# The context product of the attention turned round: split probabilities stationary, values moving

**Profiler page.** How to read it: one execution, slowest core, us unless ns; L and a number is a source line. 1 busy time by engine, 2 the same in 40 slices (tenths; PEclk the granted TensorE clock), 3 DMA queues, 4 the chain that set the end, 5 groups by cost and what they waited for, 6 DMA issues and landing times.

```text
span 3176.2 us, 44712 instructions
## 1 busy us (share of the span) xinstructions
PE 3003.0 (95%) x15376; PEld 1566.1 (49%) x15376; DVE 1969.1 (62%) x3474; ACT 993.8 (31%) x1782; POOL 772.0 (24%) x1193
## 2 busy tenths in 40 slices
PE   3799999999999769999999999999999999999999
PEld 3456666566566534444444444444444444444444
DVE  7666776776666556656555656655655665665565
ACT  3465656656555511111111111111111111111112
POOL 3254544444444211201111111110210210120110
PEclk8899999999999979999999999999999999999999
DMA  3333323232323220010010010010010010000002
GB/s 132 100 95 85 105 82 107 80 106 74 107 85 96 87 100 0 0 41 0 0 41 1 0 40 1 0 40 2 0 40 1 0 40 1 0 6 35 0 0 93
DMA packets 93150, 144.68 MB, mean 46 GB/s; under 512 B 6352, under 2 KB 54480, under 8 KB 92880
## 3 DMA queue, kind: packets, MB, share of 16 engines
q1 hardware_dynamic: 93008, 142.64, 14.6%
HBM read 100.67 MB, written 41.94 MB: 45 GB/s over the span
## 4 chain that ended last, share of the span: by engine, by line
PE 63%; issue 0%; DVE 0%; DVEq 0%; ACT 0%; ACTq 0%
PE bank L76 21%; PE bank L77 21%; PE bank L78 21%; DVE x_all L1307 0%; PE bank L1183 0%; DVEq L1090 0%; ACT yT L1210 0%; DVE acc L1233 0%; DVEq L1302 0%; DVEq L1307 0%; ACT silu_t L1195 0%; ACTq L1200 0%; DVEq L1304 0%; ACT L1193 0%; ACTq L1210 0%
## 5 line engine op out<-in xcount | busy, mean ns | idle before, releaser
L1220 DVE SCALAR_TENSOR_TENSOR mid<-bank,mid_scale,silu_t 128x512 f32<-128x512 f32 x512 | 384.1, 750 | 781.2 <-PE bank L78 781.2
L1191 ACT ACTIVATE silu_t<-bank,g_unscale 128x512 f32<-128x512 f32 x512 | 352.6, 689 | 1644.9 <-PE bank L78 1644.9
L743 DVE TENSOR_REDUCE row_max<-bank 128x1 f32<-128x128 f32 (+3 forms) x512 | 227.7, 485 | 300.9 <-PE bank L628 298.8
L76 PE MATMUL bank<-hT_hi,w_even 128*128 (+1 forms) x1024 | 390.2, 381 | 14.9 <-ACT silu_t L1195 8.3
L1225 DVE TENSOR_TENSOR mid_lo<-mid,mid_hi 128x512 f16<-128x512 f32 x512 | 384.1, 750 | 17.6
L77 PE MATMUL bank<-hT_lo,w_even 128*128 (+1 forms) x1024 | 390.2, 381 | 0.0
L78 PE MATMUL bank<-hT_hi,w_even 128*128 (+1 forms) x1024 | 390.1, 381 | 0.0
L76 PE MATMUL bank<-hT_hi,w_odd 128*128 (+1 forms) x1024 | 388.1, 379 | 0.0
L77 PE MATMUL bank<-hT_lo,w_odd 128*128 (+1 forms) x1024 | 388.1, 379 | 0.0
L78 PE MATMUL bank<-hT_hi,w_odd 128*128 (+1 forms) x1024 | 388.1, 379 | 0.0
L657 PE MATMUL bank<-p,v 128*128 128x512 f32 (+3 forms) x1024 | 310.8, 447 | 12.9 <-POOL p L1016 12.9
(11 more groups left out here) (175 smaller groups left out, 4726.6 us busy)
## 6 DMA issues: line engine op xcount, KB each, us to landing
rows<-qk_split SPq DMA_DIRECT2D x64, 512.0 KB, 3.0
w_even<-rows SPq DMA_DIRECT2D x128, 256.0 KB, 4.4
w_even<-rows SPq DMA_DIRECT2D x128, 128.0 KB, 2.6
w_f<-wg SPq DMA_DIRECT2D x10, 1024.0 KB, 5.0
w_f<-wu SPq DMA_DIRECT2D x10, 1024.0 KB, 7.1
w_f<-wd SPq DMA_DIRECT2D x10, 1024.0 KB, 9.6
x_all<-x SPq DMA_DIRECT2D x8, 512.0 KB, 9.0
x_t<-x SPq DMA_DIRECT2D x8, 512.0 KB, 5.9
```

The costliest lines, as they stand in the source:

```text
L76: nc.tensor.matmul(out, s[0], m[0], start=first, stop=False)
L743: nc.vector.tensor_reduce(row_max[:, h % 2, qt:qt + 1], bank[qt % 2][:, 0:(qt + 1) * P], AX.X, ALU.max).then_inc(max_done, 1)
L1191: nc.scalar.activation(silu_t[:, j % RING], g_bank[j % 2][:], ACT.Silu, scale=g_unscale[:, p:p + 1]).then_inc(silu_done, 1)
L1220: nc.vector.scalar_tensor_tensor(mid32[:, j % 2], u_bank[j % 2][:], mid_scale[:, p:p + 1], silu_t[:, j % RING], ALU.mult, ALU.mult).then_i ...
```

**Timings so far.**

- time, median of three executions: 3179.26 us (3177.77 to 3180.86)
- the profiled execution: 3177.96 us, span 3176.2 us, mean granted clock 0.979
- TensorE matmul busy: 3003.0 us (95%)
- TensorE weight loads: 1566.1 us (49%), beside the matmuls
- VectorE busy: 1969.1 us (62%)
- ScalarE busy: 993.8 us (31%)
- GpSimd busy: 772.0 us (24%)
- 900 to 1200 us: TensorE busy 248.72, VectorE 184.41, ScalarE 136.42, GpSimd 95.16 us
- 1200 to 1300 us: TensorE 100.00, VectorE 62.91, ScalarE 17.48, GpSimd 22.76 us

**Task.**

```python
mod = (silu(c) @ wmod)                       # sa, ca, ga, sb, cb, gb; |ga|, |gb| >= 0.25
h = layernorm(x) * (1 + ca) + sa
q, k, v = (h @ wqkv), 16 heads of 64         # rope on q and k
probs = softmax(q @ k.T / 8 + causal)        # for each of 8 batches and 16 heads, 512 x 512
ctx = probs @ v                              # 512 x 64 a head
x = x + ga * (ctx @ wo)
h = layernorm(x) * (1 + cb) + sb
x = x + gb * sum over 8 experts of (silu(h @ wg) * (h @ wu)) @ wd     # 256 -> 1024 -> 256
```

**Patch.** The context product has the operands exchanged. The stationary operand is now a 128 x 128 block of the exponents, for each pair of key tile and query tile at or below the diagonal (ten a head), and the moving one is the head's 64 values, with a column of ones behind the high half; the context comes out with the query rows on the partitions, 65 columns for each of four query tiles. The exponents and the values are split into float16 halves, so that there are three passes, 30 matmuls a head. ScalarE makes the high half of the exponents, GpSimd the low half. VectorE takes the reciprocal of the sums directly and scales the rows; every second head, TensorE transposes the 512 x 128 context by four float32 transposes into a bank, of which ScalarE takes the high half and VectorE the low half. The four diagonal blocks of the exponents lie together, so that one instruction masks them, and the transposed scores are made in that order. The context product of a head comes at the end of the next head's part of the queue, behind the projection, and its scaling one head later than before.

```diff
--- before.py
+++ after.py
...
-WOFF = [0, 512, 896, 1152]
+ROFF = [512, 896, 1152]
 PW = 1280
+VW = D + 2
...
-            v32 = sb(st, "v32", [P, 2, TT * HG, P])
+            v_hi = sb(st, "v_hi", [P, 2, TT * HG, VW], F16)
+            v_lo = sb(st, "v_lo", [P, 2, TT * HG, D], F16)
...
             p32 = sb(st, "p32", [P, 2, PW])
-            recip = sb(st, "recip", [P, S])
-            ctx32 = sb(st, "ctx32", [P, S])
+            p_hi = sb(st, "p_hi", [P, 2, PW], F16)
+            p_lo = sb(st, "p_lo", [P, 2, PW], F16)
+            inv_sum = sb(st, "inv_sum", [P, 2, TT, 1])
+            ctx_rows = sb(st, "ctx_rows", [P, TT, P])
...
+            def row_scores(qt):
+                if qt < 2:
+                    return bank[1][:, qt * P:(2 * qt + 1) * P]
+                return bank[qt - 2][:, 0:(qt + 1) * P]
+            def block_at(kt, qt):
+                return kt * P if kt == qt else ROFF[kt] + (qt - kt - 1) * P
...
                     def scores_qk(b, h, qt):
                         par, i = (h // HG) % 2, h % HG
+                        hh = H * b + h
                         if i == 0 and qt == 0:
                             pe.wait_ge(q_stacked, STACK * (G * b + h // HG + 1))
                             pe.wait_ge(k_stacked, STACK * (G * b + h // HG + 1))
-                        ready(pe, max_done, TT * (H * b + h) + qt - 1)
-                        nc.tensor.matmul(bank[qt % 2][:, 0:(qt + 1) * P], q_stack[:, par, i, 0, qt * P:(qt + 1) * P],
+                        if qt == 0:
+                            ready(pe, max_done, TT * hh)
+                        if qt == 2:
+                            ready(pe, ctx_split, CC * b + (h - 3) // 2)
+                        if qt == 3:
+                            pe.wait_ge(max_done, TT * hh + 2)
+                        to = row_scores(qt)
+                        nc.tensor.matmul(to, q_stack[:, par, i, 0, qt * P:(qt + 1) * P],
                                          k_stack[:, par, i, 0:(qt + 1) * P], start=True, stop=False)
-                        nc.tensor.matmul(bank[qt % 2][:, qt * P:(qt + 1) * P], ident_unit[:], max_mask[:],
+                        nc.tensor.matmul(to[:, qt * P:], ident_unit[:], max_mask[:],
                                          start=False, stop=True).then_inc(s_full, 1)
-                    def scores_kq(b, h, kt):
+                    def scores_kq(b, h):
                         par, i = (h // HG) % 2, h % HG
                         hh = H * b + h
-                        at = 2 * P if kt == 3 else 0
-                        to = bank[2 + min(kt, 2)][:, at:at + S - kt * P]
-                        rows = slice(kt * P, (kt + 1) * P)
-                        if kt < 3:
-                            ready(pe, exp_done, 3 * (hh - 1) + kt + 1)
-                        if kt == 0:
-                            pe.wait_ge(diag_done, hh + 1)
-                        nc.tensor.matmul(to, k_stack[:, par, i, rows], q_stack[:, par, i, 0, kt * P:], start=True, stop=False)
-                        nc.tensor.matmul(to, k_stack[:, par, i, rows], q_stack[:, par, i, 1, kt * P:], start=False, stop=False)
-                        last = nc.tensor.matmul(to, ones15[:], neg_max[:, h % 2, kt * P:], start=False, stop=True)
-                        if kt != 2:
-                            last.then_inc(st_full, 1)
+                        pe.wait_ge(diag_done, hh + 1)
+                        ready(pe, exp_done, 3 * (hh - 1) + 1)
+                        for kt in range(TT):
+                            rows = slice(kt * P, (kt + 1) * P)
+                            for part in range(2):
+                                nc.tensor.matmul(bank[2][:, rows], k_stack[:, par, i, rows], q_stack[:, par, i, part, rows],
+                                                 start=kt == 0 and part == 0, stop=False)
+                        nc.tensor.matmul(bank[2][:], ones15[:], neg_max[:, h % 2, :], start=False, stop=True).then_inc(st_full, 1)
+                        for kt in range(TT - 1):
+                            rows = slice(kt * P, (kt + 1) * P)
+                            later = slice((kt + 1) * P, S)
+                            to = bank[3][:, 0:3 * P] if kt == 0 else bank[4][:, ROFF[kt] - ROFF[1]:ROFF[kt] - ROFF[1] + (3 - kt) * P]
+                            if kt < 2:
+                                ready(pe, exp_done, 3 * (hh - 1) + 2 + kt)
+                            for part in range(2):
+                                nc.tensor.matmul(to, k_stack[:, par, i, rows], q_stack[:, par, i, part, later],
+                                                 start=part == 0, stop=False)
+                            last = nc.tensor.matmul(to, ones15[:], neg_max[:, h % 2, later], start=False, stop=True)
+                            if kt != 1:
+                                last.then_inc(st_full, 1)
                     def context(b, h):
                         par, i = (h // HG) % 2, h % HG
                         hh = H * b + h
-                        pe.wait_ge(mask_done, hh + 1)
+                        pe.wait_ge(p_hi_done, 2 * hh + 2)
+                        pe.wait_ge(p_lo_done, hh + 1)
                         if i == 0:
                             pe.wait_ge(pair_free, values_turn(b, h // HG) + 1)
                         ready(pe, ctx_done, hh)
                         for kt in range(TT):
-                            last = nc.tensor.matmul(bank[5][:, kt * P:], v32[:, par, kt * HG + i, :],
-                                                    p32[:, h % 2, WOFF[kt]:WOFF[kt] + S - kt * P],
-                                                    start=kt == 0, stop=kt == TT - 1)
+                            vh, vl = v_hi[:, par, kt * HG + i, 0:D + 1], v_lo[:, par, kt * HG + i, :]
+                            for p_part, values, first in ((p_hi, vh, True), (p_hi, vl, False), (p_lo, vh, False)):
+                                for qt in range(kt, TT):
+                                    at = block_at(kt, qt)
+                                    last = nc.tensor.matmul(bank[5][:, qt * VW:qt * VW + values.shape[1]], p_part[:, h % 2, at:at + P],
+                                                            values, start=first and qt == 0,
+                                                           stop=kt == TT - 1 and p_part is p_lo)
                         last.then_inc(pv_full, 1)
+                    def context_columns(b, h, t):
+                        pe.wait_ge(ctx_done, H * b + h + 1)
+                        pe.wait_ge(max_done, t)
+                        for tt in range(TT):
+                            last = nc.tensor.transpose(bank[0][:, tt * P:(tt + 1) * P], ctx_rows[:, tt, :], ident32[:])
+                        last.then_inc(ct_full, 1)
                     def output(b, half, t):
@@ -688,10 +727,7 @@
                             if more:
                                 scores_qk(b, h + 1, 0)
                                 scores_qk(b, h + 1, 1)
-                            for kt in range(TT):
-                                scores_kq(b, h, kt)
-                            if not first or h >= 1:
-                                context(*before(b, h))
+                            scores_kq(b, h)
                             if more:
                                 scores_qk(b, h + 1, 2)
                                 scores_qk(b, h + 1, 3)
@@ -703,6 +739,10 @@
                                 output(b - 1, g, turn(b, h))
                             elif not first and g == 2:
                                 transposes(b - 1, turn(b, h))
+                            if not first or h >= 1:
+                                context(*earlier(b, h, 1))
+                            if h % 2 == 1 and (not first or h >= 3):
+                                context_columns(*earlier(b, h, 2), TT * (H * b + h + 1) + 3 if more else TT * H * B)
                     for t, (n, what) in enumerate(((0, Q), (0, K), (0, V), (1, Q), (1, K))):
                         proj(0, n, what, ahead_banks[t], t - 3)
@@ -724,9 +764,10 @@
                         return last
                     pe.wait_ge(pair_free, turn(B, 0))
+                    context(B - 1, H - 1)
                     pe.wait_ge(ctx_split, CC * B - 1)
-                    context(B - 1, H - 1)
                     last_output(0, range(CC - 1))
+                    context_columns(B - 1, H - 1, TT * H * B)
                     last_output(1, range(CC - 1))
...
                         for qt in tiles:
-                            dve.wait_ge(s_full, TT * hh + qt + 1)
-                            nc.vector.tensor_reduce(row_max[:, h % 2, qt:qt + 1], bank[qt % 2][:, 0:(qt + 1) * P], AX.X,
+                            dve.wait_ge(s_full, TT * hh + max(qt, 1) + 1)
+                            nc.vector.tensor_reduce(row_max[:, h % 2, qt:qt + 1], row_scores(qt), AX.X,
                                                     ALU.max).then_inc(max_done, 1)
...
```

(127 more changed lines are left out.)

**Estimate beforehand.** The prediction took TensorE to bound the attention stage: 3179 us, less 82 us of TensorE work saved over 128 heads, plus 45 us of waits from GpSimd's bursts, gives 3142 us, range 3070 to 3205.

**After the run.** Slower: a run takes 1.1% more time than it did.

The changed kernel takes 3218.23 us (median of 4, 3215.42 to 3218.96) against 3180.06 us of the kernel before in the same comparison: ratio 1.0108, 95% interval 1.0096 to 1.0120. It is slower by 38 us. The forecast was 3142 us.

What follows compares the result with a forecast made beforehand.

Steps and rivals of the forecast that it cites:

- VectorE loses work and stays off the path: Attention stage: VectorE gets less to do and does not hold up TensorE; no time was put on it.
- The narrow matmuls: Context product on TensorE: 30 float16 matmuls of 64 or 65 columns take 1.3 us a head, replacing 2.21 us.
- The transposes: Context on TensorE: four float32 transposes per two heads add 0.27 us a head.
- The gain: TensorE in attention: net 0.64 us a head saved, 82 us over 128 heads.
- bursts of GpSimd: Attention: uneven GpSimd work delays ScalarE's queue and TensorE's next scores, 1.4 us every four heads, 45 us in all.
- The load itself: GpSimd in attention: 1,280 subtractions add 2.7 us a head, making 6.3 us a head.
- way to a slower kernel: Attention: matmuls at 0.055 us gain only 37 us, GpSimd's bursts cost 80 us, ending at 3222 us; slower had 0.23.
- 7.7 us a head: Attention stage before the change: TensorE's claimed busy time per head, from 284.9 us busy in 300 us with 39 heads.

**Why the prediction was wrong.**

**The main cause.** The change puts the context product and, every second head, the transposes between the end of a projection and the scores from which VectorE takes its next maxima. VectorE's queue has those maxima ahead of the rotary products that free the projection's two banks. So VectorE stood idle for 2.35 us, 1.3 of them with the projection ready, and TensorE then waited 1.1 to 1.6 us before the next projection, 38.1 us in 600, where the kernel before had no such wait. With only VectorE's order turned round (rotary products first), the changed kernel fell from 3218.2 to 3148.1 us. The same turn in the kernel before left it where it was (ratio 1.002), and the old float32 product put in the new place, with its scaling one head later as in the change, made that kernel 79 us slower. VectorE needs 3.0 us from the first maxima to the last rotary product (686.03 to 689.04). In the kernel before, TensorE had 4.8 us of work between the first scores and its next need of the banks (692.98 to 697.75), 2.2 of them the context product; in the kernel after it had 2.3 (685.83 to 688.13). That these 2.2 us of cover kept the order harmless before is worked out from these times, and fits the run with the order turned in the kernel before.

**"VectorE loses work and stays off the path": this step failed.** It has less work, 1923.8 us against 1969.1, and it is what TensorE now waits for. The forecast counted VectorE's busy time and did not ask when its input would come. Its sum had no term for the new place of the context product.

**The narrow matmuls: mis-sized, on the safe side.** The forecast took 1.3 us for 30 of them, between 0.83 by columns alone and 1.65 at the pitch of 128-column matmuls. They took 0.90, that is 0.030 us each. The transposes took 0.235 us a head where 0.27 was put. The gain was thus 1.075 us a head, 138 us over 128 heads instead of 82, and 176 us were given back, where the forecast had 45. The Trainium skill, page "TensorE: Matmul & The Clock Gate", section "Wait — 56ns, not 53.3ns?", gives columns over 2.4 GHz plus 2.5 ns at the fast clock; the estimate by it for 65 columns is 29.6 ns, and the trace agrees.

**GpSimd: near the right size, by luck.** The forecast put 45 us on bursts of GpSimd that hold up ScalarE's queue and so TensorE's scores. With the low half of the exponents left constant the kernel took 3183.5 us, 35 us less. But in the changed kernel none of TensorE's named waits between 300 and 900 us ended with ScalarE or GpSimd, and the waits for the rotary products stayed (40.9 us in 600). What changed is that VectorE's operations between SBUF tensors got shorter: the normalisation's mean fell from 1264 to 719 ns, the cast's from 1059 to 429. A middle batch lost 2.4 us of TensorE's idle time and, by the same working as below, 1.7 us of the lower clock's cost. That the shorter operations brought both is likely, and not shown apart. The load itself was put too high, at 6.3 us a head; it was 5.9 (211.2 us for 36 heads), for one mask instruction took the place of four. With this load gone the kernel is level with the one before; with VectorE's order turned it is 1.05% faster. The order is the larger of the two by a factor of two. Both together were not tried, so whether the gains add is open.

**Two numbers that came near by luck.** The forecast's way to a slower kernel ended at 3222 us, 4 us from the measured time. It rested on the narrow matmuls at 0.055 us, which took 0.030, and on 80 us for GpSimd's bursts. And the changed kernel with VectorE's order turned took 3148 us, near the forecast of 3142, with a gain of 138 us instead of 82 and much more waiting (15.7 us idle in a middle batch, 5.8 in the kernel before). The 7.7 us a head that the forecast called TensorE's busy time is the length of a head (300 us for 39); it was busy for 7.3. Nothing in the sum hangs on it.

**The clock: missing from the forecast.** Value projections that followed the longest wait ran at the lower level, 1.2 GHz: these are the starts of the kernel after behind a wait of 5.33 us, and those of the kernel before behind one of 1.91.

```profile
734.67 0.37 PE L77 MATMUL bank<-w_f,hT_hi 128*128 128x256 f16 x1 [5.33 <-DVE hT_lo L873]
735.26 0.42 PE L77 MATMUL bank<-w_f,hT_hi 128*128 128x256 f16 x1
...
739.51 0.28 PE L688 MATMUL bank<-v_hi,p_hi 128*128 128x65 f16 x4
```

```profile
708.56 0.27 PE L76 MATMUL bank<-w_f,hT_hi 128*128 128x256 f16 x1 [1.91 <-DVE hT_lo L835]
708.89 0.27 PE L76 MATMUL bank<-w_f,hT_hi 128*128 128x256 f16 x1
...
711.18 0.22 PE L625 MATMUL bank<-w_even 128*128 128x128 f16 x1
```

The same 24 matmuls take 4.84 us instead of 2.62. The granted clock was at half speed for 89.1 us between 300 and 900 us (17.1 before), in about three stretches a batch (one before). Work at half speed takes twice as long, so half of TensorE's busy time within them is what the clock cost: 7.3 us in a middle batch against 1.9. Why it fell in just these stretches is open.

**The account of a batch.** All numbers are means of the six middle batches. TensorE's work falls by 17.2 us. Its idle time rises from 5.8 to 23.5 us, by 17.7 (busy 119.4 of 125.2 us before, 108.8 of 132.3 after). The lower clock adds 5.4. That makes 5.9 us more, and 7.1 were measured, 43 us in all; 1.2 us a batch stay unplaced. The first batch adds 1.6 us, and the start and what follows the last batch's first scores take back 3.6, which gives the 40.6 us between the spans of the two profiled executions. The idle time is 8.7 us for the rotary products before a projection, 5.2 for the modulated input (1.4 before), 4.4 for the scaled rows, 1.9 for the rotary products before the transposes (1.9 before), and the rest small. The turned order tests the first of these: the idle time falls to 15.7 us and the clock's cost to 5.2. The waits for the modulated input and the scaled rows are of the kinds that the old product, put late, also brought up, but neither was taken away alone.

**What to carry to other kernels.**

When a product moves or shrinks in TensorE's queue, ask of every helper engine what TensorE did while that helper worked, and which of the helper's instructions stands first in its queue waiting for something that now comes later. A busy share does not show this; the gap in the helper's timeline just before its first instruction does (VectorE idle for 2.35 us, 1.3 of them with full banks to read). Put the instruction that frees a shared bank ahead of one whose input is not there yet: here that single reordering was worth 70 us, nearly twice the whole loss, while in the kernel before, where the input came in time, it gained nothing (ratio 1.002).

**What the runs showed of the hardware.**

- A VectorE cast of two columns from SBUF to SBUF took 1.56 and 1.28 us while GpSimd ran a subtraction, and ended with it to 0.03 us; a scalar operation that read PSUM took 0.27 us beside the same GpSimd instruction. The Trainium skill, page "SBUF — State Buffer", section "Terms", says that the port pair shared by VectorE and GpSimd is held for a whole instruction and the other blocks; the trace agrees for the casts. So the waiting, not the work, set the length of such a cast: cutting 512 columns to 2 took only 1.4 us off a 5.3 us wait.
- Float16 matmuls with 64 or 65 moving columns and a new 128 x 128 stationary block each follow at 0.030 us while the clock is at its full level (30 in 0.90 us), with the weight loads beside them; at half speed it was 0.055 us (four from 760.11 to 760.33).
- One masking instruction over 512 columns took 0.63 us on GpSimd; a run of four of 128 took 1.03 us in most heads, and up to 1.29.
- The granted clock of the profile and the matmuls' pitch fall and rise together: the clock was 0.50 from 760.0 to 770.0 us and 1.00 from 770.1 on, and matmuls of 256 columns followed each other at 0.21 us until 769.9 and at 0.11 from 770.05 on.
